# A spectral filter over NCHW images: the stores move from SyncE's DMA queue to ScalarE's, in halves by channel block

## The chip, the cores and the metric

The kernel runs on 1 core of one Trainium2 chip. The metric is the device time of one execution in microseconds (us). Three executions of the kernel before took 1627.78, 1628.33 and 1633.87 us, median 1628.33 us.

## The reference

The input x is (16, 256, 128, 128) float32, 16 images of 256 channels; w_in is (16, 256), w_out is (256, 16). What is computed for each image, cut to what matters:

```
x_proj = einsum('mc,bchw->bmhw', w_in, x)          # 256 channels -> 16 modes
fs     = fftshift(fft2(x_proj, norm='ortho'))
energy = sum of mean |fs| over the high frequencies, in 180 bins of angle
peaks  = the 2 highest peaks of the smoothed energy
gain   = 1.2 near the angles of the peaks, 0.8 elsewhere at high frequencies, 1.0 at low ones
x_enh  = ifft2(ifftshift(fs * gain)).real
out    = x + einsum('cm,bmhw->bchw', w_out, x_enh)  # 16 modes -> 256 channels, added to x
```

The gain of an image depends on the whole image, so x is read, held in SBUF while its spectrum is made, and added to when the filtered image comes back. Read and written are 268 MB each.

## The kernel before, in words

Each image (a "batch", `B = 16`) is cut into 16 tiles of 8 rows (`TILES = 16`). A tile is 1 MB: 128 partitions by `NK = 2` channel blocks by 1024 floats, so a block of a tile (a "half") is 512 KB and its rows in a partition are 4 KB long. SBUF holds 22 tiles in `x_slots` (`SLOTS = 22`): the 16 of the old batch, which wait for their addition and store, and 6 of the new one (`SPARE = 6`). Tile t of batch b lies in slot (16b + t) mod 22, so tile t of the new batch, for t from 6 on, takes the slot of tile t - 6 of the old one, and tiles 0 to 5 of the batch after it take the slots of old tiles 10 to 15.

Two stages alternate, once per batch.

- In the *stream* (`stream(old, new)` on TensorE, ScalarE and VectorE) there are 17 steps. In step s, TensorE expands two halves of the old batch's output into PSUM (`expand`, line 427), and VectorE adds them to the old x in place in the slots (`add`, line 680), which counts the semaphore `added`. TensorE then turns the new batch's tile s - 1 (`turn_tile`, line 387), which ScalarE writes out of PSUM (`write_turned`, line 559); then it projects the new tile s (`project`, line 376), for which it waits until that tile has been loaded; ScalarE copies the product (`copy_projected`, line 549). In steps 1, 5 and 9 ScalarE also copies a block of rows (`copy_rows`, line 566). Tiles 0 and 1 of the new batch are projected ahead of the stream. The halves are added in the order `ORDER`: (0,k0), (1,k0), (0,k1), (1,k1), (2,k0), (3,k0), ..., two in each step; tiles 2j and 2j + 1 are complete at the end of step 2j + 1.
- Between two streams, `transform`, `sum_modes`, `sum_bins`, VectorE's `direct` and `back` make the spectrum, its energy, the gain and the way back. Nothing is added in this stage, so nothing new can be stored.

All DMAs are issued by SyncE, in one order written out by hand (`step` in the block under `@block.sync`), on one queue. `load(b, t)` waits until its slot is free (`slot_free`, which counts landed stores) and issues 1 MB (line 314). In the stream of old batch b - 1, the four halves of old tiles 0 and 1 are stored as four DMAs of 512 KB (`store_halves`, line 328), each behind a wait on `added`; then come load 6, store 2, load 7, store 3, load 8 and so on up to store 9, load 14, load 15, and then the stores of tiles 10 to 15 and the loads 0 to 5 of the batch after. Stores 2 to 15 are one DMA of 1 MB each (`store`, line 321), each behind a wait for its tile's last addition. After the last batch SyncE waits for all slots. `freed` counts what the semaphore of a slot must have reached.

ScalarE issues no DMA in this kernel. The engines' instructions stand in program order, so an instruction that waits holds up what stands behind it on its engine. The functions that the diff touches and what calls them follow, with the line numbers that the profile uses.

Of the kernel before, what the change touches and what calls it, by code (L numbers as in the profile page):

```python
# [18 lines left out]
B, C, H, W = 16, 256, 128, 128  # L19
M = 16  # L20
NK = C // P
ROWS = 8
TILES = H // ROWS
SLOTS = 22
SPARE = SLOTS - TILES
# [10 lines left out]
PAIRS = 2 * TILES  # L36
# [5 lines left out]

ORDER = [(t + i, k) for t in range(0, TILES, 2) for k in range(NK) for i in range(2)]
ADDED = {pair: n + 1 for n, pair in enumerate(ORDER)}
HALVED = 2

HIGH_RATIO, ALPHA, BETA = 0.3, 1.2, 0.8

# [98 lines left out]
def spectral_filter(nc, x, w_in_t, w_out_t, mats, theta, bins, bin_numbers, reach, out):  # L147
# [7 lines left out]
    with ExitStack() as ctx:  # L155
# [6 lines left out]
        xs = sb("x_slots", [P, SLOTS, NK, ROWS * W])  # L162
# [111 lines left out]
        class Batch:  # L274
# [13 lines left out]

            def freed(self, t):
                slot = self.slot(t)  # L290
                tiles = range(slot, TILES * self.number + t, SLOTS)
                return 16 * (sum(2 if q % TILES < HALVED else 1 for q in tiles) + (1 if slot >= TILES else 0))

            def before(self):
                return Batch(self.number - 1)
# [7 lines left out]
        @block.sync  # L303
        def _(sp):

            sp.wait_ge(cleared, 2)
            sp.dma_start(w_in_sb[:, :, 0:M], w_in_t.rearrange("(k p) m -> p k m", k=NK)).then_inc(tables_in, 16)
            sp.dma_start(mats_sb[:], mats).then_inc(tables_in, 16)

            def load(b, t):  # L310
                slot = b.slot(t)
                if b.freed(t) > 0:
                    sp.wait_ge(slot_free[slot], b.freed(t))
                sp.dma_start(xs[:, slot], x_tiles[b.number, t]).then_inc(x_loaded[slot], 16)

            def store(b, t):
                slot = b.slot(t)
                if t < HALVED:
                    return
                sp.wait_ge(added, b.at(PAIRS, ADDED[t, NK - 1]))  # L320
                sp.dma_start(out_tiles[b.number, t], xs[:, slot]).then_inc(slot_free[slot], 16)

            def store_halves(b):
                for k in range(NK):
                    for t in range(HALVED):
                        slot = b.slot(t)
                        sp.wait_ge(added, b.at(PAIRS, ADDED[t, k]))
                        sp.dma_start(out_tiles[b.number, t][:, k], xs[:, slot, k]).then_inc(slot_free[slot], 16)

            def step(b):  # L330

                for t in range(TILES):
                    if b.number > 0 and t >= SPARE:
                        if t == SPARE:
                            store_halves(b.before())
                        if t < TILES - 1:
                            store(b.before(), t - SPARE + 1)
                    load(b, t)  # L340
                    if b.number == 0 and t == 0:
                        for n in range(2 * BANDS):
                            sp.dma_start(w_out_sb[M * n:M * n + M, n % 2, :], w_out_t).then_inc(tables_in, 16)
                        sp.dma_start(theta_sb[:], theta).then_inc(tables_in, 16)
                        sp.dma_start(bins_sb, bins).then_inc(tables_in, 16)
                        sp.dma_start(numbers_sb, bin_numbers).then_inc(tables_in, 16)
                        sp.dma_start(reach_sb[:], reach).then_inc(tables_in, 16)
                if b.number > 0:
                    for t in range(TILES - SPARE, TILES):
                        store(b.before(), t)  # L350

            batches(step)
            store_halves(Batch(B - 1))
            for t in range(HALVED, TILES):
                store(Batch(B - 1), t)

            for slot in range(SLOTS):
                tiles = range(slot, B * TILES, SLOTS)
                total = sum(2 if q % TILES < HALVED else 1 for q in tiles)
                sp.wait_ge(slot_free[slot], 16 * (total + (1 if slot >= TILES else 0)))  # L360

        @block.tensor
        def _(pe):
# [181 lines left out]
        @block.scalar  # L545
        def _(act):
            def copy_projected(b, t):
                act.wait_ge(projected, b.at(TILES, t + 1))
                nc.scalar.copy(pc[:], pj).then_inc(pc_copied, 1)  # L549

            def write_turned(b, t):
                act.wait_ge(transposed, b.at(TILES, t + 1))
                if t > TILES // 2:

                    act.wait_ge(folded, b.at(TILES // 2, t - TILES // 2))
                to = xt[:, :, ROWS * t:ROWS * t + ROWS] if t < TILES // 2 else late_rows[:]
                rows = to.rearrange("p m (j r) -> p r j m", r=2)
                src = tr.rearrange("p r (j m) -> p r j m", j=BANDS)[:, :, :, 0:M]
                nc.scalar.copy(rows, src).then_inc(xt_written, 1)  # L559

            def copy_rows(b, block):
                act.wait_ge(y_ready, b.at(BLOCKS, block + 1))
                if block >= 2:

                    act.wait_ge(ex_ready, b.at(PAIRS, 2 * BLOCK_TILES * (block - 1)))
                nc.scalar.copy(y_sb[block % 2].rearrange("p (i n) -> p i n", i=CHUNK), yp).then_inc(y_copied, 1)  # L566

            def stream(old, new):
                if old:
                    copy_rows(old, 0)  # L570
                ahead = AHEAD if old else 0
                for s in range(TILES + 1 if new else TILES):
                    if new and ahead <= s - 1:
                        write_turned(new, s - 1)
                    if old and s in ROWS_AT and ROWS_AT[s][1] == 1:
                        copy_rows(old, ROWS_AT[s][0])
                    if new and ahead <= s < TILES:
                        copy_projected(new, s)

            def transform(b):  # L580
                for g in range(GROUPS):
                    act.wait_ge(u_ready, b.at(GROUPS, g + 1))
                    to = half_done[:, MG * g:MG * g + MG].rearrange("p (i m) c k -> p i (m c k)", i=2)
                    nc.scalar.copy(to, half[g]).then_inc(u_copied, 1)

                def square(g):
                    act.wait_ge(z_ready, b.at(GROUPS, g + 1))
                    for c in (1, 0):
                        if g >= 2 and c == 0:

                            act.wait_ge(rooted, b.at(GROUPS, g - 1))
                        nc.scalar.activation(squares[g % 2][:, c].rearrange("p (m k) -> p m k", m=MG),  # L592
                                             spec[g][:, c], ACT.Square).then_inc(squared, 1)

                def root(g):
                    act.wait_ge(squares_added, b.at(GROUPS, g + 1))
                    if g >= 2:
                        act.wait_ge(modes_summed, b.at(GROUPS, g - 1))
                    nc.scalar.activation(roots[g % 2], squares[g % 2][:, 0], ACT.Sqrt).then_inc(rooted, 1)

                square(0)
                square(1)
                for g in range(2, GROUPS):
                    root(g - 2)
                    square(g)
                root(GROUPS - 2)
                root(GROUPS - 1)

            def copy_energy(b):

                act.wait_ge(energy_ready, b.at(1, 1))
                n = NBINS // 2
                nc.scalar.copy(energy[:, 1:1 + n], e_bands[:, n:NBINS]).then_inc(energy_copied, 1)
                nc.scalar.copy(energy[:, 1 + n:1 + NBINS], e_bands[:, 0:n]).then_inc(energy_copied, 1)

            def back(b):

                act.wait_ge(v_ready, b.at(GROUPS, GROUPS))
                for g in range(2):
                    nc.scalar.copy(by_mode[:, MG * g:MG * g + MG, :], back_h[g]).then_inc(v_copied, 1)  # L620

            def step(b):
                if b.number > 0:
                    for t in range(AHEAD):
                        copy_projected(b, t)
                        write_turned(b, t)
                    back(b.before())
                stream(b.before() if b.number > 0 else None, b)
                transform(b)
                copy_energy(b)  # L630


            nc.scalar.preload_act_table(ACT.Sqrt)
            batches(step)
            back(Batch(B - 1))
            stream(Batch(B - 1), None)
# [175 lines left out]
```

## Time and profile before

| what | us |
|---|---|
| median of three executions | 1628.33 |
| lowest, highest | 1627.78, 1633.87 |
| the profiled execution's own time | 1613.6 |
| its span, first to last instruction | 1611.8 |
| TensorE matmul busy | 1337.9 |
| VectorE busy | 922.2 |
| ScalarE busy | 370.3 |

The profiled execution is one run; its time is 14.7 us below the median of the others. Its span is what every row below lies in: the times in a row are from the start of the span. In a row, PE is TensorE (PEld its weight loads), DVE VectorE, ACT ScalarE, SPq SyncE's queue of instructions; L314 is line 314 of the kernel; "x_slots<-in_x" is a load and "out<-x_slots" a store. "DMA share" is the mean busy share of the 16 DMA engines. From one stream's start to the next it is about 97 us, and there are 15 streams that have both an old and a new batch; a first one only loads, and a last one only adds and stores.

### The profile page before, as it was taken

Reading aid. Unit: us, or ns where it says so; the run is one execution under the profiler, and the core shown is the slowest. Engines: PE = TensorE matmul, PEld = TensorE weight load, DVE = VectorE, ACT = ScalarE, POOL = GpSimd, SP = SyncE. Lnnn points to the kernel's source line nnn. Section 1 sums busy time; section 2 is a strip of 40 time slices with the busy share of each in tenths; the row PEclk is TensorE's granted clock in tenths of the full one; section 3 lists DMA queues with packets and bytes.
Section 4 is the critical chain, followed back from the end, with each engine's and each line's share of the span. In section 5 each row is a group of like instructions: output and inputs, shape, how many; then the busy total and the mean of one; then the engine's idle time right before and its main releaser. Section 6 shows DMA issues by size and latency. Waiting matters only on the chain.

```text
span 1611.8 us, 30306 instructions
## 1 busy us (share of the span) xinstructions
PE 1337.9 (83%) x13306; PEld 835.1 (52%) x13306; DVE 922.2 (57%) x1493; ACT 370.3 (23%) x897; POOL 0.2 (0%) x4
## 2 busy tenths in 40 slices
PE   5887988888788888888878888898888888889775
PEld 1554645546464564645546365464645546465451
DVE  7265464755656465474755646465564655647466
ACT  1321322212222221322213222121322212222210
POOL 0000000000000000000000000000000000000000
PEclk9999999999999999999999999999999999999996
DMA  9639899898998989899898998989989898998938
GB/s 346 255 138 365 334 358 362 304 378 323 364 376 309 372 311 386 337 347 370 314 364 323 353 364 311 376 314 376 366 324 368 309 361 332 370 362 319 376 133 350
DMA packets 141154, 539.90 MB, mean 335 GB/s; under 512 B 9184, under 2 KB 9824, under 8 KB 141024
## 3 DMA queue, kind: packets, MB, share of 16 engines
q1 hardware_dynamic: 141024, 537.97, 89.0%
q8 instruction: 106, 1.74, 0.4%
q14 instruction: 24, 0.20, 0.0%
HBM read 269.50 MB, written 268.44 MB: 334 GB/s over the span
## 4 chain that ended last, share of the span: by engine, by line
DMA 42%; PE 39%; DVE 12%; ACT 4%; issue 2%; SPq 1%; DVEq 0%
DMA out<-x_slots 24%; DMA x_slots<-in_x 18%; PE ps L427 10%; PE ps L376 7%; DVE x_slots L680 7%; PE ps L520 4%; PE ps L409 3%; PE ps L393 3%; PE ps L467 3%; PE ps L476 3%; PE ps L487 2%; PE ps L387 2%; ACT spectrum L620 2%; PE ps L510 1%; PE ps L501 1%
## 5 line engine op out<-in xcount | busy, mean ns | idle before, releaser
L680 DVE TENSOR_TENSOR x_slots<-ps,x_slots 128x1024 f32<-128x1024 f32 x512 | 603.0, 1219 | 401.4 <-PE ps L427 401.4
L376 PE MATMUL ps<-x_slots,w_in_sb 128*32 128x256 f32 x4096 | 289.9, 403 | 173.9 <-DMA x_slots<-in_x 131.5
L427 PE MATMUL ps<-room,w_out_sb 32*128 32x512 f32 x2048 | 310.0, 676 | 31.7 <-DVE x_slots L680 29.7
L393 PE MATMUL ps<-mats_sb 128*128 128x256 bf16 x2154 | 281.7, 277 | 0.0
L376 PEld LDWEIGHTS ps<-x_slots,w_in_sb 128*32 128x32 f32 x4096 | 115.8, 112 | 284.8 <-DMA x_slots<-in_x 150.5
L549 ACT COPY projected<-ps 128x256 f32<-128x256 f32 x256 | 95.2, 372 | 599.5 <-PE ps L376 599.5
L393 PEld LDWEIGHTS ps<-mats_sb 128*128 128x128 bf16 x2154 | 209.1, 99 | 41.2 <-issue 12.3
L387 PEld LDWEIGHTS ps<-mats_sb,projected 128*128 128x128 f32 x512 | 53.2, 145 | 199.6 <-ACT projected L549 165.3
L427 PEld LDWEIGHTS ps<-room,w_out_sb 32*128 32x128 f32 x2048 | 85.2, 191 | 136.3 <-issue 123.1
L409 PE MATMUL ps<-mats_sb,spectrum 128*128 128x128 f32 x1024 | 137.8, 280 | 14.0 <-ACT spectrum L620 12.2
L409 PEld LDWEIGHTS ps<-mats_sb,spectrum 128*128 128x128 f32 x1024 | 123.0, 191 | 45.8 <-issue 27.3
L387 PE MATMUL ps<-mats_sb,projected 128*128 128x128 f32 x512 | 117.2, 312 | 15.2 <-ACT projected L549 15.2
L559 ACT COPY late_rows<-ps 128x128 f32<-128x128 f32 x128 | 50.2, 392 | 137.5 <-PE ps L387 137.5
L698 DVE TENSOR_TENSOR room<-room 128x260 f32<-128x260 f32 x64 | 27.1, 424 | 93.7 <-ACT room L592 93.7
L559 ACT COPY image<-ps 128x128 f32<-128x128 f32 x128 | 49.1, 383 | 122.9 <-PE ps L387 122.9
L520 PE MATMUL ps<-mats_sb,spectrum 128*128 128x128 f32 x512 | 63.1, 283 | 12.1 <-DVE spectrum L775 12.1
L566 ACT COPY room<-ps 128x512 f32<-128x512 f32 x64 | 37.5, 585 | 146.3 <-PE ps L409 146.3
L673 DVE TENSOR_TENSOR image<-image,late_rows 128x128 f32<-128x128 f32 x128 | 36.3, 284 | 60.3 <-ACT late_rows L559 60.3
L520 PEld LDWEIGHTS ps<-mats_sb,spectrum 128*128 128x128 f32 x512 | 60.5, 198 | 15.3 <-DVE spectrum L775 8.4
L467 PE MATMUL ps<-mats_sb,image 128*64 128x130 f32 x1024 | 60.3, 276 | 9.1 <-DVE image L674 9.1
L467 PEld LDWEIGHTS ps<-mats_sb,image 128*64 128x64 f32 x1024 | 56.4, 137 | 13.6 <-DVE image L674 13.6
L476 PE MATMUL ps<-image,mats_sb 128*128 128x260 f32 x256 | 61.1, 390 | 0.0
(58 smaller groups left out, 692.7 us busy)
## 6 DMA issues: line engine op xcount, KB each, us to landing
x_slots<-in_x SPq DMA_DIRECT2D x256, 1024.0 KB, 8.9
out<-x_slots SPq DMA_DIRECT2D x224, 1024.0 KB, 10.8
out<-x_slots SPq DMA_DIRECT2D x64, 512.0 KB, 2.8
mats_sb<-in_mats SPq DMA_DIRECT2D x1, 609.5 KB, 4.0
w_out_sb<-in_w_out_t SPq DMA_DIRECT2D x8, 16.0 KB, 5.2
x_slots<-in_bin_numbers SPq DMA_DIRECT2D x1, 90.0 KB, 3.4
theta_sb<-in_theta SPq DMA_DIRECT2D x1, 65.0 KB, 4.0
x_slots<-in_bins SPq DMA_DIRECT2D x1, 65.0 KB, 3.7
```

The source lines that it names most:

```text
L376: mm = nc.tensor.matmul(pj[BAND * j:BAND * j + BAND, :], w_in_sb[:, k, :], xs[:, b.slot(t), k, 2 * W * rows:2 * W * rows + 2 * W], start=( ...
L387: mm = nc.tensor.transpose(tr[:, to, :], pc[:, W * r:W * r + W], matrix["ident"])
L393: nc.tensor.matmul(ps[:, bank, 0:C], idle[:, 0:P], idle, start=True, stop=True, skip_group_check=True)
L409: mm = nc.tensor.matmul(yp[:, i, :], turned_rows[:, sine, half_block, rows, :], table, start=(sine == 0), stop=(sine == 1), skip_group_che ...
L427: mm = nc.tensor.matmul(expanded[n % 3][:, i, :], w_out_sb[rows, e, P * k:P * k + P], y_sb[block % 2][rows, :], start=True, stop=True, til ...
L467: mm = nc.tensor.matmul(half[g][64 * d:64 * d + 64, m // 2, place], xt[:, MG * g + m, 64 * d:64 * d + 64], table, start=True, stop=True, t ...
L476: mm = nc.tensor.matmul(spec[g][:, c], matrix[table], half_done[:, MG * g:MG * g + MG, c, :], start=True, stop=True, skip_group_check=True)
L520: mm = nc.tensor.matmul(back_h[g][:, m, :], spectrum[:, MG * g + m, 1:1 + P], matrix["back_h"], start=True, stop=True, skip_group_check=True)
L549: nc.scalar.copy(pc[:], pj).then_inc(pc_copied, 1)
L559: nc.scalar.copy(rows, src).then_inc(xt_written, 1)
L566: nc.scalar.copy(y_sb[block % 2].rearrange("p (i n) -> p i n", i=CHUNK), yp).then_inc(y_copied, 1)
L680: nc.vector.tensor_tensor(rows, expanded[n % 3], rows, ALU.add).then_inc(added, 1)
```

## The change

SyncE's program keeps the loads alone, each behind the wait for its slot, and the final wait. ScalarE issues all stores, each of one half (512 KB), 512 of them in all; each waits for its own addition. In step s of the stream ScalarE issues the two halves that were added in step s - 1, after it has written the turned tile s - 1 and, in steps 1, 5 and 9, copied rows, and before it copies the projection of tile s. In the last stream, which has no new batch, the two halves of step 15 are issued behind the loop. Each slot is now freed by two DMAs, whichever tile lies in it. Which data moves, and the length of its rows in a partition (4 KB), stay as they were.

```diff
-HALVED = 2
             def freed(self, t):
                 slot = self.slot(t)
-                tiles = range(slot, TILES * self.number + t, SLOTS)
-                return 16 * (sum(2 if q % TILES < HALVED else 1 for q in tiles) + (1 if slot >= TILES else 0))
+                uses = (TILES * self.number + t) // SLOTS
+                return 16 * (NK * uses + (1 if slot >= TILES else 0))
...
-            def store(b, t):
-                slot = b.slot(t)
-                if t < HALVED:
-                    return
-                sp.wait_ge(added, b.at(PAIRS, ADDED[t, NK - 1]))
-                sp.dma_start(out_tiles[b.number, t], xs[:, slot]).then_inc(slot_free[slot], 16)
-
-            def store_halves(b):
-                for k in range(NK):
-                    for t in range(HALVED):
-                        slot = b.slot(t)
-                        sp.wait_ge(added, b.at(PAIRS, ADDED[t, k]))
-                        sp.dma_start(out_tiles[b.number, t][:, k], xs[:, slot, k]).then_inc(slot_free[slot], 16)
...
                 for t in range(TILES):
-                    if b.number > 0 and t >= SPARE:
-                        if t == SPARE:
-                            store_halves(b.before())
-                        if t < TILES - 1:
-                            store(b.before(), t - SPARE + 1)
                     load(b, t)
...
-                if b.number > 0:
-                    for t in range(TILES - SPARE, TILES):
-                        store(b.before(), t)
 
             batches(step)
-            store_halves(Batch(B - 1))
-            for t in range(HALVED, TILES):
-                store(Batch(B - 1), t)
...
@@ ScalarE
+            def store(b, n):
+                t, k = ORDER[n]
+                slot = b.slot(t)
+                act.wait_ge(added, b.at(PAIRS, n + 1))
+                act.dma_start(out_tiles[b.number, t][:, k], xs[:, slot, k]).then_inc(slot_free[slot], 16)
+
             def stream(old, new):
...
                     if old and s in ROWS_AT and ROWS_AT[s][1] == 1:
                         copy_rows(old, ROWS_AT[s][0])
+                    if old and s >= 1:
+                        for n in range(NK * (s - 1), NK * s):
+                            store(old, n)
                     if new and ahead <= s < TILES:
                         copy_projected(new, s)
+                if not new:
+                    for n in range(PAIRS - NK, PAIRS):
+                        store(old, n)
```

## Rows read from the trace of the kernel before

**Rows 1.** The page: busy time, DMA in 40 slices, the DMA queues.

```profile
PE 1337.9 (83%) x13306; PEld 835.1 (52%) x13306; DVE 922.2 (57%) x1493; ACT 370.3 (23%) x897; POOL 0.2 (0%) x4
...
DMA  9639899898998989899898998989989898998938
...
q1 hardware_dynamic: 141024, 537.97, 89.0%
```

**Rows 2.** The page: the chain that ended last, by line.

```profile
DMA out<-x_slots 24%; DMA x_slots<-in_x 18%; PE ps L427 10%; PE ps L376 7%; DVE x_slots L680 7%; PE ps L520 4%; PE ps L409 3%; PE ps L393 3%; PE ps L467 3%; PE ps L476 3%; PE ps L487 2%; PE ps L387 2%; ACT spectrum L620 2%; PE ps L510 1%; PE ps L501 1%
```

**Rows 3.** Waits of SyncE's queue: line, waited for; us in total, times, longest.

```profile
SPq L328 <- DVE x_slots L680: 400.5, 64, 53.3
SPq L321 <- DVE x_slots L680: 155.2, 146, 5.5
```

**Rows 4.** Chain of waits in order of time, one batch: start, us, what.

```profile
781.07 1.15 PE ps L427 x8
...
836.64 8.26 DMA x_slots<-in_x
...
844.95 1.11 PE ps L376 x16
...
878.29 1.15 PE ps L427 x8
```

**Rows 5.** Stretches: engines' busy us, granted clock, DMA share, GB/s (last two).

```profile
789.00:803.00 14.00, 12.88 (x130) 5.97 (x122) 10.43 (x10) 3.61 (x9) 0.00 (x0) 1.00 0.98 337
803.00:837.00 34.00, 26.50 (x254) 14.05 (x254) 18.80 (x25) 6.21 (x16) 0.00 (x0) 0.95 1.01 385
845.00:855.00 10.00, 8.94 (x101) 7.31 (x102) 1.95 (x7) 5.06 (x13) 0.00 (x0) 1.00 1.02 420
876.00:881.00 5.00, 4.56 (x40) 3.31 (x42) 1.54 (x2) 0.58 (x1) 0.00 (x0) 1.00 0.00 0
```

**Rows 6.** Timeline of SyncE's queue in one stream: start, us of issuing, what, count.

```profile
783.50 4.00 SPq L328 DMA_DIRECT2D out<-x_slots  x4
788.79 0.39 SPq L314 DMA_DIRECT2D x_slots<-in_x  x1
...
791.53 0.47 SPq L314 DMA_DIRECT2D x_slots<-in_x  x1
...
804.09 0.38 SPq L314 DMA_DIRECT2D x_slots<-in_x  x1
```

**Rows 7.** Line 328 at 783 to 790, the four halves.

```profile
DMA to landing us min/median/max: 2.7/2.8/2.9
```

**Rows 8.** Line 314 at 788.8, the load of tile 6.

```profile
DMA to landing us min/median/max: 5.7/5.7/5.7
```

**Rows 9.** Timeline of ScalarE: start, us, what; in brackets its idle time before, releaser.

```profile
785.88 0.58 ACT L566 COPY room<-ps 128x512 f32<-128x512 f32 x1 [4.87 <-PE ps L409]
...
790.23 0.38 ACT L559 COPY image<-ps 128x128 f32<-128x128 f32 x1 [1.50 <-PE ps L387]
791.88 0.37 ACT L549 COPY projected<-ps 128x256 f32<-128x256 f32 x1 [1.27 <-PE ps L376]
...
796.64 0.39 ACT L559 COPY image<-ps 128x128 f32<-128x128 f32 x1 [1.04 <-PE ps L387]
...
824.55 0.37 ACT L549 COPY projected<-ps 128x256 f32<-128x256 f32 x1 [4.04 <-PE ps L376]
...
849.11 0.59 ACT L584 COPY image<-ps 128x520 f32<-128x520 f32 x1 [1.74 <-PE ps L467]
```

**Rows 10.** Timeline of VectorE: the two additions of a step.

```profile
792.93 2.35 DVE L680 TENSOR_TENSOR x_slots<-ps,x_slots 128x1024 f32<-128x1024 f32 x2 [0.73 <-PE ps L427]
```

**Rows 11.** Line 314 at 28 to 34, first batch: issue ns least/median/most.

```profile
L314 SPq DMA_DIRECT2D x_slots<-in_x x3: 2359/2368/2509, 28.3 to 33.3; - x3
```

**Rows 12.** Line 321 at 1605, the last store.

```profile
DMA to landing us min/median/max: 5.5/5.5/5.5
```

**Rows 13.** Timeline of TensorE: first projection ahead of a stream.

```profile
379.78 1.07 PE L376 MATMUL ps<-x_slots,w_in_sb 128*32 128x256 f32 x16 [0.67 <-DMA x_slots<-in_x]
```

More of the change, by code:

```diff
@@ L347, in step @@
                         sp.dma_start(reach_sb[:], reach).then_inc(tables_in, 16)
-                if b.number > 0:
-                    for t in range(TILES - SPARE, TILES):
-                        store(b.before(), t)
             batches(step)
-            store_halves(Batch(B - 1))
-            for t in range(HALVED, TILES):
-                store(Batch(B - 1), t)
             for slot in range(SLOTS):
-                tiles = range(slot, B * TILES, SLOTS)
-                total = sum(2 if q % TILES < HALVED else 1 for q in tiles)
-                sp.wait_ge(slot_free[slot], 16 * (total + (1 if slot >= TILES else 0)))
+                total = len(range(slot, B * TILES, SLOTS))
+                sp.wait_ge(slot_free[slot], 16 * (NK * total + (1 if slot >= TILES else 0)))
         @block.tensor
```

## Prediction, before the kernel had run

> **What bounds the kernel now.** I read the page first. No engine is full (TensorE 83%, VectorE 57%, ScalarE 23%), while one DMA queue keeps the 16 DMA engines 89% busy, with one dip in each period of about two and a half slices [rows 1]. The chain of waits gives 42% to DMAs, stores 24% and loads 18% [rows 2]. So the transfers bound it, but not everywhere; the next view is the chain in order of time through one batch. There a store is followed by the load that takes its slot, and that load by the projection: load 15 is issued at 836.64, when store 9 has landed, itself lands 8.26 us later at 844.90, and TensorE starts 0.05 us behind it. From there to the next stream's first expansion (878.3) TensorE, ScalarE and VectorE hand work to each other, some 33.4 us [rows 4]. So a period of 97 us has two parts: from a stream's start (781.1) to the landing of load 15, 63.8 us, in which transfers decide, and 33.4 us in which they don't. The stretches say the same: the DMA share is 0.98 to 1.01 from 789 to 837, and 0.00 from 876 to 881, where all that may move has moved [rows 5]. What the change is worth is therefore read from one date, the landing of load 15, measured from the stream's start. Bytes that move after it are free until the share's hole is used up; bytes that move before it cost.
>
> By this date the kernel before has moved 20 MB since the stream's start: loads 6 to 15 and stores 0 to 9. It could not be fewer, since load 15 takes the slot of tile 9. SyncE's order holds stores 10 to 15 back behind load 15, though additions up to step 14 are done by then.
>
> **SyncE's waits that go.** SyncE waits 155 us for additions ahead of 1 MB stores, and 400 us ahead of halves [rows 3]. The second is the idle stage between streams. The first holds loads up: load 7 is issued at 791.53 [rows 6] behind store 2, although the halves of tile 1 are out by about 790, 2.8 us after the fourth issue. But from 789 on the engines are busy meanwhile with what stands in the queue, so I count this at nothing; what is late next is the transfers themselves.
>
> **First stores, later.** Before, the four halves are issued between 783.50 and 787.5, each as its addition ends, and land 2.8 us later; load 6 follows the third at 788.79 [rows 6, 7]. After the change they stand on ScalarE behind the copy of rows in step 1, which ends at 785.88 + 0.58 = 786.46 [rows 9]. The first half is issued at 786.5 and lands at 789.3; the others follow at the full one-way rate. That rate is 420 GB/s where only stores are in flight (845 to 855 [rows 5]), or 1.0486/0.420 = 2.50 us for 1 MB, 1.25 for a half. The third half, which frees tile 0, lands at 791.8: load 6 is issued 3.0 us later than before.
>
> **Load 6 to 15, shared with eager stores.** Before, load 6 is nearly alone and lands after 5.7 us at 794.5 [rows 8]. After the change ScalarE issues the halves of step 2 at about 790.6, behind the write at 790.23 [rows 9]: 1 MB is in flight beside load 6. From step 2 to 7 TensorE takes tiles that are there already, (796.64 - 790.23)/2 = 3.2 us a step [rows 9], so ScalarE issues 1 MB each 3.2 us, more than can move beside the loads; a backlog of two to three stores builds up and stays. So loads never have the engines alone. How two queues share 16 engines no row shows. One end is loads first: load 6 then costs its 5.7 us. The other end is stores first: it waits for all 1 MB in front and more. I take the middle, equal parts, the nearest thing to the order of before, which alternates one load and one store: 1 MB of stores moves while load 6 does, 2.5 us more. Load 6 lands at 791.8 + 5.7 + 2.5 = 800.0, 5.5 us later than before.
> The Trainium skill says so too: by DMA: Bandwidth & Descriptors, section Queues, rings and completion order, SyncE and ScalarE each own a ring on each of the same 16 engines, and an engine goes round between rings packet by packet. By that, equal parts hold as long as both rings have work; no run of before has two busy queues to show it.
>
> Then nine more loads, one store with each. Before, from load 9 (issued at 804.09 [rows 6]) to load 15 (issued at 836.64 [rows 4]) there are 6 such pairs: 32.55/6 = 5.43 us for 2 MB, which is 385 GB/s [rows 5]. I take this, the row of mixed traffic. 9 x 5.43 = 48.9, so load 15 lands at 848.9, against 844.9: +4.0 us. (Before, the nine took 50.4, as store 2 and load 7 came slowly, 337 GB/s from 789 to 803.) The ends: at the one-way 2.50 us each it is 9 x 5.0 = 45, load 15 at 845.0, and nothing is lost; at 337 GB/s, 1.0486/0.337 = 3.11 us, it is 9 x 6.22 = 56, load 15 at 856.0, +11.1 us.
> 15 streams: 15 x 4.0 = +60 us.
>
> **ScalarE's own cost.** An issue took 0.38 to 0.47 us on SyncE in the stream [rows 6]; ScalarE has none in this trace, so I take 0.4, and the ends are 0.38 and the 2.37 us of a full queue [rows 11]. Two are 0.8 us a step. The wait on `added` is over when they come: the second addition of a step ends at 792.93 + 2.35 = 795.28 [rows 10], and the next step's write, behind which its store stands, at 797.03 [rows 9]. Behind the two stands the copy of the projection, and behind that TensorE's turn. In a plain step ScalarE is idle 1.27 us ahead of that copy (791.88), so TensorE's projection hides 0.8; in steps 5 and 9 the copy of rows (0.58) takes part of this and 0.1 us shows. In the steps that decide, ScalarE waits 4.04 us for TensorE, which waits for a load. Behind load 15 it is idle 1.74 us, while TensorE makes the first group of line 467 (849.11) [rows 9]: hidden too. Cost taken: 0. Without this cover it would be 0.8 us behind load 15, 12 us in all. With issues of 2.37 us, two are 4.7: 3 us behind load 15, 45 us. That row has seven loads of 1 MB outstanding; I expect four loads and 3 MB of stores at most, and take the near end.
>
> **What comes back.** The loads 0 and 1 of the next batch come earlier, since only some 4 MB of stores (not 6) remain behind load 15 and no longer stand ahead of them in one queue. TensorE waits for load 0 by 0.67 us in some batches [rows 13], part of it hidden by VectorE's chain: I take 0.3 us each for 14, -4 us. At the end, the last store is 1 MB that lands 5.5 us after its issue [rows 12]; now it is a half, 2.8 [rows 7]: -3 us. The earlier end of the transfers in each period gives nothing; the hole ahead of the stream grows from 5 us [rows 5] to some 10.
>
> **Sum.** +60 - 4 - 3 = +53 us on the profiled execution's 1613.6: 1667. The median shown stands 14.7 us above that execution; with the same distance 1628.3 + 53 = 1681 us.
>
> **The rivals.** (1) Slower than the forecast: mixing two queues runs at the slow end, or ScalarE's issues meet a full queue. For it speaks that the rate falls whenever both directions meet with few transfers queued (337 GB/s); against it, that a deep queue holds 385. At 3.11 us for 1 MB it gives 15 x 11.1 - 7 = +160, 1788 us. (2) No change: the lower mixed rate comes from the turns between loads and stores in one queue, and two queues hide it: 2.50 us, 0 - 7, 1621 us. (3) Faster: the loads get through first, as their queue has nothing before them and stores give way. Its place is load 6 to 15: 791.8 + 5.7 + 45 = 842.5, -2.4 us in each of 15 streams, with the 7: -43, 1585 us. It decides as soon as a load takes less than (844.9 - 797.5)/9 = 5.27 us with load 6 unshared, or 4.98 us with it shared. For it speak SyncE's 155 us of waits; against it, that the share is full in this stretch, so that earlier issues move no more bytes, and more stores are now in front.
> The Trainium skill speaks for rival 3: Perfetto Trace Analysis, section DMA Optimizations, suggests one issuing engine for inputs and another for outputs. This trace shows no gain that it could bring, as the engines are full where loads are late.
> (4) The change does not do what it says, the stores still coming late because ScalarE waits: no row for it, under 1 in 50, in with (1).
>
> **Chances.** Forecast 0.51, rival 1 0.16, rival 2 0.15, rival 3 0.18. What a measurement can tell here is about 0.5%, 8 us. Faster by more: 0.18; within: 0.15; slower: 0.67. The forecast's own range is 1640 to 1735; rival 2 lies below it. The range given, 1612 to 1755, takes in rival 2, the top of rival 3's and the lower half of rival 1's.
>
> **What would show it.** In the profile after: two hardware queues with about 269 MB each; in the timeline the first half issued by ScalarE some 5.4 us into the stream (2.4 before); load 6 landing near 19 us into it (13.4 before); later loads 5.4 us apart; load 15 near 68 us (63.8 before); DMA share in the hole ahead of a stream zero for longer, about 10 us; the share of DMA busy over the longer span below 89%. Rows of ScalarE's issues at 0.35 to 0.8 us. I am wrong if loads come under 5 us apart, if they take more than their half beside a backlog of stores, or if ScalarE's copies start late behind its issues.

## The result and the profile after

The kernel after takes 1657.38 us (median of 4 runs, 1655.75 to 1664.0), the kernel before 1630.4 us beside it: ratio 1.0172, 95% interval 1.0136 to 1.0208, or 27 us slower. Forecast were 53 us slower, 1681 us, with 1612 to 1755 as the range.

The page of the kernel after; the lines answer to [rows 1, 2]. The last two lines are its DMA issues: count, KB each, median us from issue to landing.

```profile
span 1655.8 us, 30530 instructions
...
PE 1343.3 (81%) x13306; PEld 834.9 (50%) x13306; DVE 922.4 (56%) x1493; ACT 370.4 (22%) x897; POOL 0.2 (0%) x4
...
DMA  9549699696987969699696996969789696996918
...
q1 hardware_dynamic: 70880, 269.52, 41.9%
q10 hardware_dynamic: 73728, 268.47, 40.7%
...
DMA out<-x_slots 24%; DMA x_slots<-in_x 22%; PE ps L400 8%; DVE x_slots L665 6%; PE ps L349 5%; PE ps L493 4%; PE ps L440 4%; PE ps L449 4%; PE ps L460 3%; PE ps L382 2%; ACT spectrum L605 2%; PE ps L483 1%; PE ps L360 1%; PE ps L474 1%; PE ps L366 1%
...
x_slots<-in_x SPq DMA_DIRECT2D x256, 1024.0 KB, 10.4
out<-x_slots ACTq DMA_DIRECT2D x512, 512.0 KB, 12.3
```

The engines do the same work in the same busy time. The DMAs' share of the chain is 46% (42% before, but 45% in a second profile of the same kernel, so this says little). The two queues together are busy 82.6% instead of 89.0%, and the digits of the DMA row show why: the dip of each period is deeper and longer. Less transfer time, more waiting for it: the transfers are better packed and stand in the wrong places.

The stretches of one stream of the kernel after (it starts at 801.3) answer to [rows 5]; the columns are the same.

```profile
809.00:823.00 14.00, 11.86 (x124) 5.85 (x128) 10.36 (x9) 3.69 (x10) 0.00 (x0) 1.00 1.01 359
823.00:857.00 34.00, 25.09 (x232) 13.34 (x228) 17.69 (x22) 5.84 (x15) 0.00 (x0) 0.95 1.03 418
...
893.00:901.00 8.00, 7.12 (x62) 6.39 (x60) 3.18 (x5) 2.40 (x3) 0.00 (x0) 1.00 0.00 0
```

Where loads and stores run together the engines now move 418 GB/s, before 385. Around the start of the next stream they stand still for longer: from the last packet of one period to the first of the next it is 14.1 us here, 8.5 of them ahead of the stream's start; in the stream of [rows 5] it was 6.2 us, 2.9 of them ahead. The chain in order of time of the kernel after answers to [rows 4]: start, us, what.

```profile
801.33 1.15 PE ps L400 x8
...
813.95 12.17 DMA out<-x_slots
826.14 12.32 DMA x_slots<-in_x
...
841.44 14.03 DMA out<-x_slots
855.48 12.25 DMA x_slots<-in_x
867.74 0.04 issue
```

The issues of ScalarE in the kernel after, where SyncE's stood before [rows 6]: start, us of issuing, what, count.

```profile
806.15 2.89 ACTq L545 DMA_DIRECT2D out<-x_slots  x4
810.50 1.17 ACTq L545 DMA_DIRECT2D out<-x_slots  x2
813.57 1.36 ACTq L545 DMA_DIRECT2D out<-x_slots  x2
```

The first half is issued 4.8 us into the stream (2.4 before). The halves of the chain, 512 KB each, take 12 to 14 us to land, and the loads behind them 12 us (8.3 before); each of the two queues moves about half of the bytes meanwhile. Load 15 lands at 867.74, 66.4 us into the stream.

The next table is worked out from the traces: landing of loads 6, 8 and 15 and start of the projection of tile 15, in us from the stream's first expansion, mean of the 15 streams that have both batches, and the mean distance from stream to stream (the period). The experiments e1 to e11 follow below.

```
kernel                          load 6  load 8  load 15  proj. 15  period
before, first profile             13.9    26.0     63.2      63.6   97.14
before, second profile (e1)       13.9    26.0     63.8      64.0   97.94
after                             20.4    31.4     66.6      66.6  100.09
e2 early first stores             14.5    31.4     65.8      66.1   99.62
e5 half a step behind             15.8    30.5     65.0      65.1   98.59
e3 tiles 10-15 held back          20.0    31.8     62.8      64.7   98.18
e6 the same, less filler          20.4    31.6     62.5      62.7   96.43
e7 all three                      15.3    30.5     58.8      59.8   93.31
e8 before, less filler            13.9    26.2     64.2      64.4   98.78
e9 load 7 held                    21.0    35.2     67.6      67.7  101.19
e10 all three, load 7 held        15.4    33.0     59.0      60.1   93.57
e4 before, stores in halves       14.1    26.4     63.4      63.7   97.13
e11 one queue, eager halves       16.4    30.1     71.0      73.6  107.13
```

### The profile page after: what moved, and what is told of

The parts are those of the page before. It is cut to its first block, busy times and chain, and to the rows that moved or that the text cites. A ratio compares the mean times of both kernels' runs of the same rounds, so it can differ in the third digit from the quotient of the medians.

```text
span 1655.8 us, 30530 instructions
## 1 busy us (share of the span) xinstructions
PE 1343.3 (81%) x13306; PEld 834.9 (50%) x13306; DVE 922.4 (56%) x1493; ACT 370.4 (22%) x897; POOL 0.2 (0%) x4
## 4 chain that ended last, share of the span: by engine, by line
DMA 46%; PE 34%; DVE 13%; ACT 4%; issue 2%; SPq 0%; DVEq 0%
DMA out<-x_slots 24%; DMA x_slots<-in_x 22%; PE ps L400 8%; DVE x_slots L665 6%; PE ps L349 5%; PE ps L493 4%; PE ps L440 4%; PE ps L449 4%; PE ps L460 3%; PE ps L382 2%; ACT spectrum L605 2%; PE ps L483 1%; PE ps L360 1%; PE ps L474 1%; PE ps L366 1%
## 5 line engine op out<-in xcount | busy, mean ns | idle before, releaser
L366 PE MATMUL ps<-mats_sb 128*128 128x256 bf16 x2154 | 275.5, 273 | 0.0
L349 PEld LDWEIGHTS ps<-x_slots,w_in_sb 128*32 128x32 f32 x4096 | 111.8, 112 | 320.1 <-DMA x_slots<-in_x 219.5
L366 PEld LDWEIGHTS ps<-mats_sb 128*128 128x128 bf16 x2154 | 205.5, 97 | 38.3 <-issue 12.3
L382 PE MATMUL ps<-mats_sb,spectrum 128*128 128x128 f32 x1024 | 144.3, 288 | 14.0 <-ACT spectrum L605 14.0
L382 PEld LDWEIGHTS ps<-mats_sb,spectrum 128*128 128x128 f32 x1024 | 130.2, 201 | 47.9 <-issue 29.4
L493 PE MATMUL ps<-mats_sb,spectrum 128*128 128x128 f32 x512 | 62.9, 282 | 21.7 <-DVE spectrum L760 21.7
L493 PEld LDWEIGHTS ps<-mats_sb,spectrum 128*128 128x128 f32 x512 | 59.9, 196 | 26.1 <-DVE spectrum L760 19.4
## 6 DMA issues: line engine op xcount, KB each, us to landing
out<-x_slots ACTq DMA_DIRECT2D x512, 512.0 KB, 12.3
```

Source lines behind the costliest of these rows:

```text
L349: mm = nc.tensor.matmul(pj[BAND * j:BAND * j + BAND, :], w_in_sb[:, k, :], xs[:, b.slot(t), k, 2 * W * rows:2 * W * rows + 2 * W], start=( ...
L366: nc.tensor.matmul(ps[:, bank, 0:C], idle[:, 0:P], idle, start=True, stop=True, skip_group_check=True)
L382: mm = nc.tensor.matmul(yp[:, i, :], turned_rows[:, sine, half_block, rows, :], table, start=(sine == 0), stop=(sine == 1), skip_group_che ...
L493: mm = nc.tensor.matmul(back_h[g][:, m, :], spectrum[:, MG * g + m, 1:1 + P], matrix["back_h"], start=True, stop=True, skip_group_check=True)
```

## The experiments

**A second profile of before.** No edit.

> The kernel before, unchanged, for a second profiled execution. The profiled execution of before took 1613.6 us, the other runs 1628 to 1634; the change's profiled execution stands at its own median. If 1613.6 is one execution's luck, this profile lies at 1625 to 1635 with a period of about 98 us; if profiling itself makes this kernel faster, it is 1610 to 1617 again with 97.1.

Measured: profiled execution 1628.1 us (span 1626.3), median 1627.74, ratio 0.9978 (0.9946 to 1.0009); 28 runs of before beside it lie between 1620.2 and 1644.3. So 1613.6 was the luck of one execution. The spans set against each other say +44.0 us for the change; with the second they say 1655.8 - 1626.3 = +29.5, near the 27 of the medians: 15 x (100.09 - 97.94) = +32.3, -2.8 in the last stream (53.2 instead of 56.0 us), and -0.1 ahead of the first. Differences from one span to another are worth no more than some 15 us here. The dates within a stream, means of 15, are firmer (load 15 at 63.2 and 63.8 in the two profiles of the same kernel), and I compare with the second profile.

The last stream is not firm: 52.7 and 56.0 us in these two profiles of one kernel. It goes with TensorE's granted clock. The last streams of before (first and second profile), of the kernel after and of e5, in this order, with the columns of [rows 5] (the clock stands behind "(x0)"):

```profile
1559.10:1611.80 52.70, 29.49 (x176) 12.22 (x176) 37.69 (x32) 1.76 (x3) 0.00 (x0) 0.77 0.80 319
1570.30:1626.30 56.00, 33.41 (x176) 14.25 (x176) 37.69 (x32) 1.75 (x3) 0.00 (x0) 0.70 0.76 300
1602.60:1655.80 53.20, 32.72 (x176) 14.04 (x176) 37.70 (x32) 1.76 (x3) 0.00 (x0) 0.73 0.80 316
1579.90:1628.90 49.00, 27.63 (x176) 11.85 (x176) 37.69 (x32) 1.76 (x3) 0.00 (x0) 0.83 0.86 343
```

So a difference of 3 us in the last stream shows nothing of a change.

**First stores early.**

```diff
+                    if old and s <= 1:
+                        for n in range(NK * s, NK * (s + 1)):
+                            store(old, n)
-                    if old and s >= 1:
+                    if old and s >= 3:
                         for n in range(NK * (s - 1), NK * s):
```

> The changed kernel, but ScalarE issues the halves of steps 0 and 1 in their own step, not one step later (two queues and halves as in the change). Theory (load 15's date is the start of the first stores plus the bytes in front of it): first store 2.4 us into the stream (4.8), load 6 issued at 7.7 (10.2), load 15 landed at 64.2 (66.6), 15 x 2.4 = 36 us less than the changed kernel: about 1621 us. Rival (the time is lost in ScalarE's own chain, behind its DMA issues): load 15 stays at 66.6, 1657 us or more.

Measured: 1646.59 us, ratio 1.0095 (1.0053 to 1.0137). Load 6 was issued 2.0 us earlier (2.5 expected) and landed 5.9 us earlier, and it was worth only 11 us: load 8 stayed at 31.4. The theory's shift of everything behind falls. TensorE did wait for loads 6 and 7 in the kernel after (tile 6 is projected at 20.5 there and tile 7 at 25.5; here it is 19.5 and 22.7, and before 19.4 and 22.6). But its next wait, for load 8, ends near 31.4 in both, and takes that gain back.

**Half a step behind.** The early first stores, and besides them the rest of the lateness that "one step behind" brings: the first half of a step is issued in its own step.

```diff
...
+                    if old and 3 <= s < TILES:
+                        store(old, 2 * s - 1)
+                        store(old, 2 * s)
```

> The changed kernel, with ScalarE issuing each half as early as its chain allows: steps 0 and 1 in their own step, from step 2 on the first half of a step in its own step and the second one step later. In the run with early first stores, loads 6 and 7 came 6 us sooner but load 8 at 31.4 as in the changed kernel, since the block of tile 2 that frees its slot was issued at 12.3 and landed at 21.4 (before: issued at 10.0, landed at 17.0). Theory (load 8's date is tile 2's store, late by the step that ScalarE is behind and by sharing with loads): issued near 10, load 8 at about 29, all later loads 2 us sooner, 15 x 2 = 30 us less than with early first stores alone: about 1617 us. Rival (only the sharing of the two queues sets it, the store would meet the loads anyway): load 8 at 31, 1640 to 1647 us.

Measured: 1631.66 us, ratio 1.0018 (0.9992 to 1.0044), as fast as before. The gain over the kernel after, 26 us, is as large as the loss. But not by the expected way: load 8 came at 30.5, not 29. Tile 2's last half was issued at 10.0 (799.4), when the kernel before issues that tile's store, and the trace of this kernel gives for it (line 545, one issue):

```profile
L545 ACTq DMA_DIRECT2D out<-x_slots x1: 338/338/338, 799.4 to 799.4; - x1
...
DMA to landing us min/median/max: 11.2/11.2/11.2
```

Before, a whole tile needed 7.0 us there (means of 15 streams: 10.1 us here, 7.5 before). On load 8 the rival, the meeting with other transfers, was right for the larger part (4.5 of its 5.4 us stay). The 26 us are 1.5 us in each of 15 periods and 4 us in the last stream (49.0 instead of 53.2). The last stream's part goes with its granted clock (0.83 against 0.73 above). In the periods 1.5 of the 2.15 us lost are back: load 15 lands at 65.0, before at 63.8.

**Load 7 held.** One wait more on SyncE, ahead of load 7.

```diff
+                    if b.number > 0 and t == SPARE + 1:
+                        sp.wait_ge(slot_free[b.slot(t + 1)], b.freed(t + 1))
                     load(b, t)
```

> The changed kernel with one wait more on SyncE: load 7 is issued only when the stores of tile 2, which free load 8's slot, have landed. Nothing else moves; TensorE needs tile 7 at 22.5 us into the stream. Issuing these stores earlier had gained only 0.9 us on load 8, since their landing took 11 us beside loads 6 and 7 (7.0 for tile 2 in the kernel before). Theory (two rings share equally, so loads 6 and 7, which nobody needs yet, hold up the stores that load 8 waits for): tile 2's last half, issued at 12.3, lands at about 17.5 instead of 22.2, load 7 near 23, load 8 near 27.5 (31.4), load 15 at 62 to 63, period 96, 15 x 4 = 60 us less than the changed kernel: about 1600 us. Rival (the stores are late because 16 engines start reading slowly there, or because of ScalarE): load 8 at 31 or later, 1657 us or more.

Measured: 1670.94 us, ratio 1.0236 (1.0185 to 1.0287). The theory missed: tile 2's last half landed at 21.1 instead of 21.6 (means of 15 streams), and loads 7 and 8 behind it only at 30.3 and 35.2. The stretches of this run (stream start 810.7) say what the engines did, GB/s last:

```profile
823.00:827.00 4.00, 4.00 (x42) 2.51 (x40) 3.02 (x3) 1.13 (x3) 0.00 (x0) 1.00 0.99 241
827.00:829.00 2.00, 2.00 (x26) 0.73 (x24) 1.30 (x2) 0.96 (x2) 0.00 (x0) 1.00 0.97 365
829.00:833.00 4.00, 2.12 (x26) 0.80 (x25) 2.36 (x2) 0.44 (x2) 0.00 (x0) 0.89 1.02 414
```

They were counted as busy, at 241 GB/s: when the first load comes behind some 7 us of stores alone, both directions are slow for some 4 us, with load 7 in flight (242 GB/s in the kernel after, 12.3 to 16.3 us into the stream, mean of 15) or without. Then the rate rises, 365 and 414. So load 7 was not what stood in front. From 15 to 18 us into the stream ScalarE's queue hardly moves, although tile 2's last half was issued at 12.2: 13 to 86 GB/s, beside load 6 alone with 184 to 244. That is the rival's place (a slow start of reading). What holds the stores there no run isolates.

**All three, load 7 held** (the version below with this wait).

> The run with all three changes (early halves, stores of tiles 10 to 15 behind load 15, fewer filler products), with load 7 held until the stores of tile 2 have landed. Theory: tile 2's last half, issued at 10.0, lands near 16.5 (20 to 21), load 8 near 26.5 (30.5); TensorE's steps of 3.3 us and the chain of store and load give part of it back: load 15 at 55 to 57 (58.8), period 90 to 92 (93.3), 1515 to 1535 us. Rival: no gain, 1551 us, if the later loads are bound by the chain from store to load alone.

Measured: 1559.49 us, ratio 0.9557 (0.9509 to 0.9605), against 0.953 without the wait. Here tile 2's last half did land 2 us earlier (18.2), and load 7's date, 27.9, took it back and more: tile 7 is projected at 28.0, in e7 at 22.7. The rival's number holds (no gain); its reason, the chain from store to load, is not shown by it.

**Tiles 10 to 15 held back.** ScalarE stores tiles 0 to 9 as in the change, SyncE stores the others in whole behind load 15, as before.

```diff
+                if b.number > 0:
+                    for t in range(HELD, TILES):
+                        store(b.before(), t)
...
                 t, k = ORDER[n]
+                if t >= HELD:
+                    return
```

> The changed kernel, but tiles 10 to 15 are stored in whole by SyncE behind load 15, as before; ScalarE stores tiles 0 to 9 in halves. Theory (bytes in front of load 15): 10 MB of stores instead of 12.4 land ahead of load 15, 2.4 x 2.5 = 6 us: load 15 at 60.5 us into the stream, period 94.0, 15 x 6.1 = 92 us less than the changed kernel: about 1566 us, faster than before. Rival (the loss is the late first stores alone, 2.4 us, and the equal sharing of two queues costs nothing): load 15 stays at 66 to 67, 1650 to 1657 us.

Measured: 1631.94 us, ratio 1.0007 (0.9981 to 1.0033). The sign and the place are right, the size is not: 25 us of the 92. Loads 12 to 14 come 3 us apart once ScalarE's stores have run out (51.6, 54.9, 57.6), where they come 5 us apart in the kernel after. That shows what stores in front of a load cost. But load 15 lands at 62.8, not 60.5, since it waits for the last half of tile 9 (landed 54.8 us into the stream shown, where load 15 is issued); and its projection starts 1.8 us after the landing. The chain shows TensorE itself in these steps (stream start 786.0; load 15 landed at 848.9):

```profile
843.67 1.07 PE ps L412 x8
844.74 0.37 PE ps L372 x2
845.11 1.97 PE ps L378 x18
847.08 1.00 PE ps L361 x16
...
849.52 1.97 PE ps L378 x18
851.49 1.05 PE ps L361 x16
```

Line 378 is filler: products whose results nobody uses, which are there to keep TensorE busy and its granted clock up. It is 18 products in 1.97 us here; a step is 4.4 us with it.

**The same with less filler.** `WARM_BEFORE = {10: 8, 11: 8, 12: 8, 13: 6, 14: 4, 15: 4}` instead of 8, 12, 14, 16, 18, 18.

> The run with held-back stores of tiles 10 to 15, with fewer of the products that only keep TensorE busy (steps 11 to 15: 8, 8, 6, 4, 4 instead of 12, 14, 16, 18, 18). There load 15 landed at 62.8, but its projection began at 64.7, since TensorE's own steps of 4.4 us were then the longest. Theory (holding back worked and TensorE's filler ate it): projection of tile 15 at 62.9, period 96.4, 15 x 1.8 = 27 us less than with held-back stores alone: about 1605 us. Rival (TensorE's granted clock falls in these steps and the stage behind runs slower): no gain or a loss, 1630 to 1650 us.

Measured: 1602.42 us, ratio 0.9839 (0.9793 to 0.9885), as expected; the projection of tile 15 starts at 62.7. Of the 31 us by which its span is shorter than that of e3, 26 are in the periods and 5 ahead of the first stream (96.0 us instead of 101.1), where only the filler differs.

**Before with less filler**, the control for it.

> The kernel before (one queue, its stores) with the same cut of filler products. Theory: TensorE waits for loads in steps 8 to 15, so the filler costs nothing there: within 0.5% of before. Rival (the filler delays it, or its lack lowers the clock): over 0.5% off in either direction.

Measured: 1632.3 us, ratio 1.0018 (0.9989 to 1.0047). Ahead of the first stream it is 3.9 us less than in the second profile of before. The periods are not shorter: 98.78 us, 0.8 more than there, which is no more than the two profiles of before differ. The granted clock of the profiled run is 0.937 instead of 0.964. So with one queue the smaller filler gains nothing in the periods, and e7's gain is not that of the filler alone.

**All three.** Half a step behind for tiles 0 to 9, tiles 10 to 15 behind load 15, less filler.

> Two queues, halves of tiles 0 to 9 issued by ScalarE as early as its chain allows, tiles 10 to 15 by SyncE behind load 15, and fewer filler products. Theory: load 8 at 29, load 15 at 58 to 60 (10 MB of stores ahead of it, 418 GB/s), period 92 to 94, 15 x 4 to 6 less than before: 1545 to 1575 us. Rival (the chain from a store's issue by its landing and the load behind it, some 25 us from load 9 to load 15 in the run with held-back stores, does not shrink): load 15 at 62, 1600 us.

Measured: 1551.45 us, ratio 0.953 (0.9489 to 0.9571): the version that beats both kernels, the one before by 4.7%. Its chain (stream start 750.0) has one store and one load in which TensorE waits, and then its own steps of 3.1 us:

```profile
772.86 14.38 DMA out<-x_slots
787.26 12.85 DMA x_slots<-in_x
...
803.32 1.00 PE ps L361 x16
804.32 1.07 PE ps L412 x8
806.33 1.07 PE ps L361 x16
```

The nearest kernel with one queue is e8: it too stores tiles 10 to 15 behind load 15 and has the smaller filler, and it takes 1632 us. What is between the two is the second queue together with the halves.

**Stores in halves on one queue**, everything else as before.

```diff
-                sp.dma_start(out_tiles[b.number, t], xs[:, slot]).then_inc(slot_free[slot], 16)
+                for k in range(NK):
+                    sp.dma_start(out_tiles[b.number, t][:, k], xs[:, slot, k]).then_inc(slot_free[slot], 16)
```

> The kernel before with all stores as two DMAs of 512 KB, on SyncE's one queue, in the same order and behind the same waits. In the changed kernel loads come 5.1 us apart beside stores and the engines move 418 GB/s, before 5.4 us and 385 GB/s. Theory (two queues do it: the engines need not turn from one direction to the other between transfers): the pace stays 5.4 us, time within 0.5% of before. Rival (the smaller stores do it): 5.1 us a pair, load 15 3 us earlier, about 1585 us.

Measured: 1616.98 us, ratio 0.9938 (0.9905 to 0.9971). Loads stay 5.3 us apart from load 8 on, so the size of the stores doesn't make the pace. The 0.6% that it gains I can't place.

**One queue, eager halves.** SyncE's order is 6 halves, loads 6 and 7, 4 halves, loads 8 and 9, and so on.

```diff
+                    if b.number > 0 and t >= SPARE and t % 2 == 0:
+                        store(b.before(), 0 if t == SPARE else 2 * (t - SPARE) + 2, 2 * (t - SPARE) + 6)
                     load(b, t)
```

> One queue, SyncE's, with the stores in halves and early, nearly in the order in which the changed kernel has them in flight: the 4 halves of tiles 0 and 1 and 2 more, loads 6 and 7, 4 halves, loads 8 and 9, and so on, so that always 2 to 4 halves stand ahead of a pair of loads and 11 MB of stores before load 15. In the changed kernel the engines move 418 GB/s in this stretch, packets of 4 KB take 160 ns; in both kernels with one queue 364 to 391 GB/s, 170 ns. Theory (two rings do it, one ring pays at each turn between load and store): 380 to 395 GB/s again, loads 5.3 us apart or more, load 15 at 65 to 68, 1640 to 1680 us. Rival (a deeper backlog of stores does it): 410 to 418 GB/s.

Measured: 1760.5 us, ratio 1.0845 (1.0802 to 1.0889), worse than I expected. Stretches of 4 us and the whole, stream start 847.5:

```profile
872.00:876.00 4.00, 1.44 (x14) 1.14 (x10) 2.36 (x2) 0.39 (x1) 0.00 (x0) 1.00 0.96 302
880.00:884.00 4.00, 4.00 (x26) 2.06 (x18) 1.46 (x2) 0.77 (x2) 0.00 (x0) 0.59 1.01 413
884.00:888.00 4.00, 3.48 (x36) 1.67 (x34) 3.03 (x5) 1.35 (x3) 0.00 (x0) 1.00 0.96 309
892.00:896.00 4.00, 4.00 (x25) 1.50 (x18) 0.89 (x1) 0.64 (x2) 0.00 (x0) 0.50 1.02 418
872.00:906.00 34.00, 22.94 (x180) 11.46 (x176) 13.38 (x18) 4.07 (x11) 0.00 (x0) 0.77 0.97 327
```

A single queue reaches 413 to 418 GB/s while it stores, and falls to 302 to 309 where it turns to loads, though the engines count as busy. It is 327 GB/s over 34 us where the kernel after has 418. But this doesn't settle the rival. Counted from issue to landing, 22 to 56 us into the stream, 4.9 MB are in flight on average in the kernel after and never under 3.5; in this one it is 3.4, down to 1.5, and in the kernel before 3.3. SyncE waited for landings before it issued the next pair of loads, so that the backlog was no deeper than before. The order of one queue thus costs much, and two queues with more in flight are faster. Which of the two, the second queue or the depth, makes the 418, no run separates.

## Why the prediction was right, step by step

Direction, place and kind of the loss were right: load 15 lands later than before, the stage behind it is as long as it was, the hole between the transfers of two periods grows (14 us; some 10 forecast). The size was forecast double. Part of that is the profile it was built on, which lies 14.7 us under its median: against it the span grows by 44.0 us (15 x 2.95 of it in the periods), against the second by 29.5. Within a stream load 15 moved by 3.4 and 2.8 us, forecast were 4.0, and that it came so near is partly luck: load 6 lost more than forecast, and the nine loads behind it gained more. The terms:

- *First stores later*: load 6 forecast to be issued 3.0 us later, measured 2.4 (10.1 against 7.7). ScalarE issues the first half at 806.15 while its copy of rows, begun at 806.14, still runs; I had let it wait for the copy's end.
- *Load 6 beside eager stores*: forecast +5.5 us, measured +6.5 (20.4 against 13.9). Right in size, but this date doesn't decide: e2 moved it by 5.9 us and load 8 not at all. What decides is load 8, 5.4 us late. In means of 15 streams: tile 2's last half is issued 2.2 us later (12.2 against 10.0) and lands 4.0 us later (21.6 against 17.6), and load 8 behind it takes 1.4 us more. e5, with everything issued early, gives only 0.9 of the 5.4 back. By load 8's landing 5.2 MB of stores have landed, where before it is 4.0, beside 3 loads each time. That is counted, and no run isolates its price; that load 7 is not the culprit e9 shows.
- *Nine more loads at 5.43 us*: **the term that was mis-sized.** Measured 46.2/9 = 5.13 us, and 418 GB/s where I took 385. From load 8 to load 15 it is 5.03 against 5.40 us. I took the one-queue mix as the nearest row, and named the one-way rate as the end that would bring no change. What was measured is near that end, 2.50 us for 1 MB: with it, and 20.4 for load 6, load 15 would come at 65.4 (66.6 measured). In the kernel before the nine take 49.8 us in the second profile, so they are 3.6 us shorter now, where the forecast had 1.5. The premise that failed is that engines with a DMA share near 1 can't move more: the share was 1.01 at 385 GB/s [rows 5], it is 1.03 at 418 and 0.99 at 241 (e9). It tells that transfers are under way, not at which rate. By the sum as put, 15 x 4.0; measured against the second profile 15 x 2.8. (A bound of rival 3, 4.98 us, is 44.9/9 = 4.99; nothing rests on it.)
- *Equal parts*: right from load 8 on. From 28 to 64 us into the stream, q1 moves 197 to 223 GB/s and q10 196 to 222, in each 4 us, mean of 15 streams. The Trainium skill has this in DMA: Bandwidth & Descriptors, section Queues, rings and completion order; the trace agrees there. It was not so where load 8's date is made: from 15 to 18 us q1 moves 181 to 298 GB/s and q10 30 to 115 (in each 1 us), with stores issued at 12.2 still to land. The cause of this stays open.
- *ScalarE's issues at no cost*: right (median 0.446 us, at most 1.78). One copy of a stream, that of tile 2's projection, comes 0.5 us late behind four issues, in a step that nothing waits for: tile 5 is projected at 16.4 in both kernels. In the last stream ScalarE issues up to eight halves in a row, and an issue then takes up to 1.2 us. Its timeline in the kernel after, in brackets its idle time before:

```profile
1607.43 7.93 ACTq L545 DMA_DIRECT2D out<-x_slots  x8
1618.81 0.59 ACT L539 COPY room<-ps 128x512 f32<-128x512 f32 x1 [10.80 <-PE ps L382]
1618.82 7.90 ACTq L545 DMA_DIRECT2D out<-x_slots  x8
1631.31 0.59 ACT L539 COPY room<-ps 128x512 f32<-128x512 f32 x1 [11.91 <-PE ps L382]
```

  Even here they delay nothing: the issues end at 1615.36, and the copy at 1618.81 waits for TensorE (line 382). The copies stand 16.2 and 28.7 us into this stream; in the second profile of before, without any issue on ScalarE, they stand at 17.0 and 29.7.

- *Loads 0 and 1 earlier, -4*: TensorE waited for load 0 in 9 of 15 streams of the second profile, 9.0 us in all, and in none of the kernel after. From the projection of tile 15 to the next stream it is 33.45 us now, 33.90 in the second profile and 33.57 in the first: -7 or -2 us in 15 streams. *Last half, -3*: its landing took 3.3 us, not 5.5. From the last addition to the end it is 4.3 us instead of 6.5: -2.2.
- *SyncE's waits at nothing*: they are gone, and what SyncE waits for are landings of stores. The Trainium skill's advice to separate the inputs' engine from the outputs' (Perfetto Trace Analysis, section DMA Optimizations) is not refuted by the 27 us: the rate rose by 9%, and in e7 two queues, with the stores that free a needed slot issued early, the others behind load 15 and less filler, are 4.7% faster than before. What lost in the change was when the stores are issued and which of them.

So the forecast was right on the late start and on the sign of the bytes in front, and rival 2 on the rate; together they give half of the sum. Held-back stores (e3) and earlier issue (e5) each bring the time back to that of the kernel before, in the periods all but 0.2 and 0.7 us.

Open: why halves alone on one queue gain 0.6%; whether the second queue or the deeper backlog makes the higher rate; and how much of load 8's delay is the slow turn from stores to loads, which the kernel before has as well (337 GB/s [rows 5]).

## What to carry to other kernels

Where transfers bound a stretch, count the bytes that must land before the date on which the engines wait, and keep everything else behind that date. Here two queues, once both had a backlog, moved as much of the one direction as of the other, whichever was needed first. One queue keeps the order in which its transfers were issued; with two queues the program has to see to it. Put the second queue to use with the order kept (here: stores that free a needed slot at once, the rest behind the last load), and then look again at what TensorE does in the steps that no longer wait.

## What the runs showed of the hardware

- Loads and stores from two queues, 4.9 MB in flight, run at the rate of one direction alone: 418 GB/s, 4 KB packets of 159 to 160 ns on either queue. From one queue with 3.3 MB in flight it is 380 to 385 (mean packet 170 to 171 ns) when they alternate MB by MB; with blocks of 2 MB (e11) it is 327, and 302 to 309 in the 4 us of a turn.
- Also with two queues the first load behind a burst of stores is slow: 241 GB/s for 4 us (e9). The mean packet of a load then takes 284 ns in the kernel after and 329 in e9, of a store 235 and 224, while the median of the loads stays at 159; the next 2 us have 365 GB/s, then it is 414.
- Issuing a half on ScalarE takes 0.34 us, and beside a running copy. In a row they take 0.34, 0.44, 0.79 and then 1.2 us each, which is the time in which 512 KB move.
- Executions of one unchanged kernel lay between 1617.05 and 1644.3 us; a single profiled execution can stand 15 us from the median.
- The length of the last stream, 56.0 to 49.0 us, goes with TensorE's granted clock in it, 0.70 to 0.83. Eight products of line 400 take 1.14 us at 2.4 GHz and 2.02 at 1.2 GHz (1612.77 in the kernel after).
